# Routing-weight product of a gated expert MLP moved from VectorE to GpSimd for batches 1 to 3

**Trace summary.** How to read it: one execution, slowest core, us unless ns; L and a number is a source line. 1 busy time by engine, 2 the same in 40 slices (tenths; PEclk the granted TensorE clock), 3 DMA queues, 4 the chain that set the end, 5 groups by cost and what they waited for, 6 DMA issues and landing times.

```text
span 178.1 us, 3579 instructions
## 1 busy us (share of the span) xinstructions
PE 165.8 (93%) x1316; PEld 154.5 (87%) x1317; DVE 132.6 (74%) x436; ACT 72.6 (41%) x133; POOL 83.7 (47%) x88
## 2 busy tenths in 40 slices
PE   7959478999999999999999999999999999999992
PEld 2434138999999999998999999998999999999991
DVE  0699987899977998999779997999487733333343
ACT  3499603854445353321342633302544143222240
POOL 2599829799399422540434214602543023333320
PEclk9995799999999999999999999999999999999998
DMA  4999742540000000400000003100000013000001
GB/s 141 297 404 305 230 123 70 169 88 4 0 0 4 6 0 0 90 3 0 4 0 2 4 0 48 40 4 0 0 4 2 0 20 72 2 4 0 0 0 59
DMA packets 4881, 9.77 MB, mean 55 GB/s; under 512 B 480, under 2 KB 3120, under 8 KB 4864
## 3 DMA queue, kind: packets, MB, share of 16 engines
q1 hardware_dynamic: 4816, 9.47, 18.1%
q0 software_dynamic: 48, 0.08, 0.1%
HBM read 7.98 MB, written 1.05 MB: 51 GB/s over the span
## 4 chain that ended last, share of the span: by engine, by line
PE 70%; DVE 25%; issue 2%; ACT 1%; POOL 1%; DVEq 0%; POOLq 0%
PE gate L348 22%; PE down L386 21%; PE up L348 19%; DVE work L594 9%; DVE top L590 8%; PE gate L395 2%; DVE xs L731 1%; DVE h L708 1%; DVE h L699 1%; PE misc L302 1%; PE misc L318 1%; PE misc L316 1%; PE misc L294 1%; ACT silu_sb L501 1%; PE up L277 1%
## 5 line engine op out<-in xcount | busy, mean ns | idle before, releaser
L810 POOL TENSOR_TENSOR h_lo<-h,h_hi 128x512 fp32r<-128x512 f32 x32 | 41.4, 1294 | 77.3 <-ACT h_hi L512 77.3
L512 ACT ACTIVATE h_hi<-h 128x512 fp32r<-128x512 f32 (+1 forms) x36 | 21.9, 608 | 48.4 <-DVE h L708 39.7
L348 PE MATMUL gate<-yT_hi,w_hi 128*128 128x256 f32 x136 | 36.0, 288 | 1.2 <-DVE h L708 0.6
L348 PE MATMUL gate<-yT_hi,w_lo 128*128 128x256 f32 x136 | 34.5, 278 | 0.0
L699 DVE TENSOR_TENSOR h<-gate,c_sb 128x512 f32<-128x512 f32 (+1 forms) x24 | 15.4, 642 | 22.9 <-ACT gate L499 20.9
L348 PE MATMUL up<-yT_hi,w_hi 128*128 128x256 f32 x128 | 32.3, 277 | 0.0
L348 PE MATMUL up<-yT_hi,w_lo 128*128 128x256 f32 x128 | 32.3, 277 | 0.0
L386 PE MATMUL down<-w_hi,h_hi 128*128 128x256 f32 x128 | 31.9, 283 | 0.0
L386 PE MATMUL down<-w_lo,h_hi 128*128 128x256 f32 x128 | 31.7, 281 | 0.0
L805 POOL TENSOR_TENSOR w_lo<-raw,w_hi 128x1024 fp32r<-128x1024 f32 (+1 forms) x13 | 29.8, 2301 | 1.0 <-DVE y L628 0.9
L348 PEld LDWEIGHTS gate<-yT_hi,w_hi 128*128 128x128 f32 x136 | 25.6, 188 | 2.1 <-issue 2.0
(11 more groups left out here) (126 smaller groups left out, 249.7 us busy)
## 6 DMA issues: line engine op xcount, KB each, us to landing
raw<-wpack SPq DMA_DIRECT2D x12, 512.0 KB, 4.4
xs<-x SPq DMA_DIRECT2D x4, 256.0 KB, 6.9
out<-xs SPq DMA_DIRECT2D x8, 128.0 KB, 2.1
c_sb<-cT SPq DMA_DIRECT2D x4, 128.0 KB
raw<-wpack SPq DMA_DIRECT2D x1, 256.0 KB, 2.6
qk_sb<-qk_in SPq DMA_DIRECT2D x1, 192.0 KB, 5.5
qk_sb<-qk_in SPq DMA_DIRECT2D x1, 96.0 KB, 2.5
const_sb<-const POOLq DMA_DIRECT2D x1, 80.0 KB, 3.6
```

The costliest lines, as they stand in the source:

```text
L348: last = pe.matmul(dst[s % 2][:, q * NTOK:(q + 1) * NTOK], w[:, wk], y_part[:, g, k * NTOK:(k + 1) * NTOK], start=(y_part is yT_hi and k = ...
L512: act.activation(h_hi[rows, s % 3, 0:cols], h32[rows, s % 2, 0:cols], ACT.Copy).then_inc(hhi_done, 1)
L810: pool.tensor_tensor(h_lo[:, s % 3, :], h32[:, s % 2, :], h_hi[:, s % 3, :].bitcast(F32), ALU.subtract).then_inc(hlo_done, 1)
```

**Old kernel.**

| | before |
|---|---|
| median of 3 runs | 179.61 us (179.55 to 180.31) |
| profiled execution | 179.87 us |
| its span | 178.1 us |
| mean granted TensorE clock | 0.977 |
| TensorE busy | 165.8 us, 93% |
| VectorE busy | 132.6 us, 74% |
| ScalarE busy | 72.6 us, 41% |
| GpSimd busy | 83.7 us, 47% |
| chain that ended last | PE 70%, DVE 25%, issue 2%, ACT 1%, POOL 1% |
| VectorE times `c_sb`, L699 | 24 instructions, 642 ns each |
| GpSimd low part of h, L810 | 32 instructions, 1294 ns each |
| ScalarE silu in the gate bank, L499 | 24 instructions, 546 ns each |

**Computes.**

```
def attention(ctx, adj_raw, Wq, Wk, gamma_raw):      # adj_raw = layernorm(x)
    sim = einsum over heads of Q, K / (sqrt(d) * H)
    threshold = 76th largest of each row of 256
    A = sigmoid(sim) * (sim >= threshold)
    A = (A + A.T) * 0.5
    return (1 - gamma) * adj_raw + gamma * A

def ffn(x, ...):
    combine = renormalised top-2 softmax weights, one per token and expert
    h = silu(x @ w_gate[e]) * (x @ w_up[e])
    moe_out = sum over e of combine[:, e] * (h @ w_down[e])
    shared_out = (silu(x @ sw_gate) * (x @ sw_up)) @ sw_down
    return moe_out + shared_out * sigmoid(x @ shared_gate_w)

x = x + tanh(g_xattn) * attention(ctx, layernorm(x), ...)
x = x + tanh(g_ffn) * ffn(layernorm(x), ...)
```

**Change tried.** In batches 1 to 3 ScalarE writes silu of the expert chunks to the SBUF tile `silu_sb` instead of back into the gate bank, GpSimd multiplies that tile by `c_sb` into `h32` just before it makes the low part of the same slot, and VectorE multiplies `h32` by the up bank only. Batch 0 is left as it is.

```diff
@@ ScalarE, silu(s) @@
                 if m < PAIRS:
                     shared = shared_cols(m)
+                    if s >= SLOTS:
+                        shared = 512
                     if shared < 512:
                         last = act.activation(gate_ps[s % 2][:, shared:], gate_ps[s % 2][:, shared:], ACT.Silu)
                     if shared > 0:
@@ VectorE, hidden(s) @@
                 shared = shared_cols(m)
-                if shared < 512:
+                if shared < 512 and g == 0:
                     dve.wait_ge(c_in, 16 * (g + 1))
                     h = h32[:, s % 2, shared:].rearrange("p (q n) -> p q n", n=NTOK)
                     dve.tensor_tensor(h, gate_ps[s % 2][:, shared:].rearrange("p (q n) -> p q n", n=NTOK),
@@ GpSimd @@
+            def times_c(s):
+
+                g, m = s // SLOTS, s % SLOTS
+                shared = shared_cols(m)
+                pool.wait_ge(silu_done, s + 1)
+                pool.wait_ge(c_in, 16 * (g + 1))
+                low_made(pool, s - 2)
+                pool.tensor_tensor(h32[:, s % 2, shared:].rearrange("p (q n) -> p q n", n=NTOK),
+                                   silu_sb[:, s % 2, shared:].rearrange("p (q n) -> p q n", n=NTOK),
+                                   c_sb[:, g % 2, None, :].to_broadcast([P, 2 - shared // NTOK, NTOK]),
+                                   ALU.mult).then_inc(hid_done, 1)
+
             def hidden_lo(s):
...
@@ GpSimd, loop over slots @@
                 if m == 7 and g + 1 < NB:
                     rstd2(g + 1)
+                if g >= 1 and C_SLOT <= m < PAIRS:
+                    times_c(s)
                 if m < PAIRS:
                     hidden_lo(s)
```

**Estimate beforehand.** TensorE was taken to set the time; 179.6 us before, plus 2.6 for late y at the ends of batches 1 and 2 and 0.4 at the end of batch 3, gave 182.6 us, range 180.9 to 184.3.

**Effect.** New time over old: 1.051, so slower.

The change makes the kernel slower: 1.051 times the time before (95% interval 1.0464 to 1.0557), where 182.6 us had been predicted, 1.017 times. Six runs took 187.87 to 192.78 us, median 190.99, against 179.58 before; the ratio leaves out the three above 191 us, which are over 1.5% above the fastest, so it stands for about 188.7 us. The profiled execution took 188.09 us with a span of 186.3 us.

The account below looks back on a forecast made before the run.

Parts of the forecast that it names:

- TensorE sets the time and VectorE has little to give: From 40 us on TensorE waits for VectorE only 0.6 us, slot 5 of batches 1 and 2; at most that is gained.
- A loop over GpSimd of 4.15 us a slot: Low part, next routing product, VectorE's and ScalarE's steps follow in turn: 4.15 us a slot, where products came 3.1 apart.
- The product of slot 3, the first full one in which the loop counts, 1 us earlier than before: Slot 3's product ends about 1 us earlier, at 83.0; slot 6's, three loops later, at 95.45, 2.0 us later than before.
- head start: Slot 3's product ending about 1 us earlier, at 83.0, from which three loops were counted to slot 6.
- y takes as long as before, 0.73 us, and only starts later: After slot 6, y's first half moves from about 97.4 to 99.4; no slower normalise was counted.
- A stall of 1.3 us for y at each of two ends: Ends of batches 1 and 2: TensorE wants y at 98.17, gets it about 99.4; 2.6 us together, including the 0.6.
- 0.4 us at the end of batch 3: Slot 7's low part is done at 174.1, but its down matmul wants it at 173.7: 0.4 us more.

Follow-up runs that it names:

- y without GpSimd beside it: The change, with GpSimd starting slot 7's routing product only after both halves of y are normalised (batches 1 and 2): 188.62 us, ratio 1.0472.
- low part behind: The change, with GpSimd making the low part of slot s after the routing product of slot s + 1 (batches 1 to 3): 188.33 us, ratio 1.0491.

**Why the prediction was wrong.**

The direction was right: slower was forecast, and the kernel is slower. The size was not: 3.0 us were forecast, and about 9.2 us came (5.1%). The main cause is that GpSimd's instructions, in their program order, make the normalised y of the next batch late at the ends of batches 1 and 2, so that TensorE waits 2.9 us for it each time. With the same GpSimd work in another order the kernel took 181.1 us instead of about 188.7. The traces put the loss together so: late y, with TensorE's clock at its full level, 3.5 us at each of two ends; the halved clock behind one of them, 1.1; the last batch, 0.7. That makes 8.8 us, and as batch 1 began 0.5 us earlier in the change's trace, the profiled execution took 8.2 us more than the one before (188.09 instead of 179.87).

- **TensorE sets the time and VectorE has little to give: right.** VectorE's busy time fell by 9.5 us and none of it was seen in the time, since TensorE had waited for VectorE only 0.6 us.
- **A loop over GpSimd of 4.15 us a slot: right.** The low part, the routing product, VectorE's up product and ScalarE's high part follow each other at 4.10 us, where before the products caught up at 3.1 us a slot after the top-k rounds. Where the low part was put behind the next routing product, the first step was 3.3 us, and with TensorE's clock at 1.00 in both (filling matmuls in the wait) the kernel's span was 2.8 us shorter than with the chained order (183.2 instead of 186.0 us; batches of 39.4 instead of 40.6).
- **The product of slot 3, the first full one in which the loop counts, 1 us earlier than before: wrong.** It was in the sum as a head start for the loop. It ended 21.3 us into the batch, as before. VectorE now waits 0.9 us in slot 2 for the routing product, because six small GpSimd instructions for the next batch's layer norm (2.1 us) stand ahead of it in GpSimd's order. I had looked at GpSimd's large instructions only. So slot 6's product came 2.9 us late and not 2.0; with those six moved back slot 3's product ended 20.3 us into the batch and y started 1.0 us earlier.
- **y takes as long as before, 0.73 us, and only starts later: wrong.** It took 1.67 us, with 1.34 us for the half that TensorE waits for first instead of 0.41. GpSimd starts its routing product 0.07 us before y. With GpSimd held until y was done, y took 0.74 us; with two GpSimd instructions in a row beside it, 2.62 us. Holding GpSimd gave only 0.4 us an end, with the clock at 1.00, as slot 7's product then came late and TensorE waited for that.
- **A stall of 1.3 us for y at each of two ends: mis-sized.** With TensorE kept busy in the wait, and its clock so at 1.00, it was 3.5 us (batches of 40.6 us instead of 37.1). The missing head start gives 0.9, the slower y 0.9 and the transposes starting from rest 0.3 (0.76 us where 0.44 of them was left to see behind running matmuls); with the 1.3 forecast that makes 3.4.
- **TensorE's clock was not in the sum: a missing step.** Behind the 2.84 us wait in batch 1 the granted clock was at its half level for 3.4 us (0.83 over ten), and the batch took 1.1 us more than with the clock at 1.00. Three kernels took one part of the cause away each: the six small instructions moved back, GpSimd held until y was done, and the low part behind the next routing product. In all three the clock was halved at both ends, and their times stayed at 188.3 to 188.6 us though y was finished 0.9 to 1.2 us earlier in batch 1. For two of them the price of both ends is measured by keeping TensorE busy in the wait: 3.3 us with the low part moved (188.3 against 185.0 us), and 1.6 us with GpSimd held (188.6 against 187.0 us, with intervals that overlap). The Trainium skill, "TensorE: Matmul & The Clock Gate", section "HAM oscillation — how this bites in real kernels", describes this: a wait between runs of matmuls lets the clock fall to 1.2 GHz, and the next matmuls begin at it. The traces agree for most ends; behind the second wait of the change, 2.93 us, the clock stayed at 1.00.
- **0.4 us at the end of batch 3: too small.** It was forecast for the last low part. The change in batch 3 alone cost 0.9 us (ratio 1.0048, interval 1.003 to 1.0067); in the change's own trace the last batch is 0.7 us longer.

Why y waits for GpSimd is stated in the Trainium skill, "SBUF — State Buffer", section "Who interferes with whom": GpSimd shares one of VectorE's two pairs of SBUF ports, a `tensor_scalar` in a two-port mode takes that pair, and whichever starts first keeps it for its whole instruction. The numbers here agree, in the hold-up of one or two whole GpSimd instructions and in what is spared: MAX8, which reads one SBUF input, took 0.41 us beside GpSimd's product as without it. That the two-port mode is the reason was not tried by itself.

What stays open: how often the clock falls in the timed runs of the change. One trace can't tell it, and the change with TensorE kept busy in the wait (ratio 1.0484, interval 1.0425 to 1.0543) is not told apart in time from the change (1.051, interval 1.0464 to 1.0557). The device time of that kernel is itself 2.0 to 3.2 us above its span, where the others' are 1.7 to 1.9 us above, and no run here says why. What y's hold-up alone is worth in time isn't settled either, as the intervals overlap; batch lengths put the gain of holding GpSimd at 0.4 us an end, and slot 7's product is then the next thing that is late. What the six small instructions cost in time was not tried with the clock at 1.00.

**What to carry to other kernels.**

Before work goes to an engine with idle time, write down that engine's whole program order around it, the small instructions too, and follow the loop from engine to engine: its period, 4.1 us here, and what stands ahead of its first turn decide, not the engine's busy share of 47%. Then ask what else runs while the moved instruction runs; an fp32 `tensor_scalar` of VectorE over SBUF waited here for the whole of a GpSimd instruction. And where TensorE comes to wait for some microseconds, count the clock behind the wait as well: here it hid the gain of a repair that was worth 3.7 us against the change once the clock was kept up (185.0 against about 188.7 us), and two others that brought y 0.9 to 1.0 us forward showed nothing in time beside it.

**What the runs showed of the hardware.**

VectorE's `tensor_scalar` of 128x256 fp32, SBUF to SBUF, took 0.41 us by itself and 1.34 us when it started 0.07 us behind a GpSimd `tensor_tensor` of 1.26 us. VectorE's top-k isn't slowed beside GpSimd, as four lines of the change's timeline in batch 2 show, two of either engine:

```profile
119.59 1.30 POOL L824 TENSOR_TENSOR h_lo<-h,h_hi 128x512 fp32r<-128x512 f32 x1 [1.20 <-ACT h_hi L514]
120.54 0.41 DVE L592 MAX8 top<-work 128x8 f32<-128x256 f32 x1
120.85 1.29 POOL L817 TENSOR_TENSOR h<-silu_sb,c_sb 128x512 f32<-128x512 f32 x1
...
120.93 0.41 DVE L596 MATCH_REPLACE8 work<-top,work 128x256 f32<-128x256 f32 x1
```

TensorE's granted clock fell to half behind waits of 2.84 us (the change, batch 1), of 2.66 us (the small instructions moved back, both ends), of 2.0 and 1.9 us (y without GpSimd beside it) and behind two waits of 1.1 and 0.8 us with two transposes between them (low part behind), and not behind one wait of 2.93 us (the change, batch 2). With nine filling matmuls seen in the trace, 2.1 us of a 2.8 us gap, it stayed at 1.00 at both ends, and so it did with six and with four of them in the two other kernels that had the fill. Without the fill it fell at seven of eight such ends.
